# Experts of a routed layer: first product with units on the partitions, two slots at a time, routing weights put on the outputs

### What does this kernel compute?

```python
w = (macro_full[:, :, None] * micro_full).reshape(T, NUM_EXPERTS)   # one group of 2 experts per token
gate = silu(einsum('td,edf->tef', xf, gate_w))                      # 128 -> 256 units, each expert
up = einsum('td,edf->tef', xf, up_w)
h = gate * up
out = einsum('te,tef,efd->td', w, h, down_w)                        # weights w of token and expert
```

### What does the change do?

Slots are padded in pairs: each group is padded to 256 rows, which makes 72 slots, 36 pairs. For a pair, the first layer's weights become the loaded operand and the 256 transposed tokens are streamed, so that its result has units on the partitions and tokens along the row; the second layer takes blocks of it as loaded operand without transposes. The weights of the pair's group are copied by GpSimd into a tile `chosen` at a fixed address, two buffers. The routing weights, which lie per token, are put on the outputs of the two experts by VectorE, which also adds them. ScalarE copies the transposed rows in VectorE's place. A loop body has four pairs, with the first and last body outside the loop, 9 bodies in all.

```diff
@@ -15,8 +15,7 @@
 EXPERTS, FF, RG = 8, 256, 4
 EPG = EXPERTS // RG
 GUW = EPG * 2 * FF
-DNC = EPG * FF // P
-SLOTS = NT + RG
+SLOTS = NT + 2 * RG
 ROW = D + EPG
 SCALE = HD ** -0.5
 EPS_LN, EPS_TOPK, EPS_DEN = 1e-5, 1e-9, 1e-12
@@ -1282,8 +1281,8 @@
                 cur, shift = 1 - cur, 2 * shift
             running = counts[:, cur]
 
-            then(dve.tensor_scalar(padded[:], running[:, NT - 1, :], float(P - 1), None, ALU.add))
-            then(dve.tensor_scalar(padded[:], padded[:], 7, 7, ALU.logical_shift_right, ALU.logical_shift_left))
+            then(dve.tensor_scalar(padded[:], running[:, NT - 1, :], float(2 * P - 1), None, ALU.add))
+            then(dve.tensor_scalar(padded[:], padded[:], 8, 8, ALU.logical_shift_right, ALU.logical_shift_left))
             then(dve.tensor_copy(starts[:, 0], padded[:]))
             then(dve.memset(starts[:, 1, 0:1], 0.0))
             for g in range(1, RG):
@@ -1357,49 +1356,52 @@
 def experts(nc, name, sorted_rows, sorted_out, slot_group, w, identity):
...
     with Phase(nc, name) as ph:
...
+        NR, PAIRS, HALVES = 4, SLOTS // 2, FF // P
+        WIDE = 2 * P
+        rows = ph.sb("rows", [P, NR, 2, ROW], F32)
+        xT = ph.sb("xT", [P, 2, WIDE], F32)
+        chosen = ph.sb("chosen", [P, 2, EPG, 2 * FF], F32)
+        gate = ph.sb("gate", [P, 2, EPG, HALVES * WIDE], F32)
+        hidden = ph.sb("hidden", [P, 2, EPG, HALVES, WIDE], F32)
+        y = ph.sb("y", [P, 2, 2, D], F32)
+        y_part = ph.sb("y_part", [P, 2, 2, D], F32)
+        p_gate = ph.ps("p_gate", [P, EPG, HALVES * WIDE])
+        p_up = ph.ps("p_up", [P, EPG, HALVES * WIDE])
         p_xT = ph.ps("p_xT", [P, 2, SEQ])
...
+        p_y = ph.ps("p_y", [P, 2, 2, EPG, D])
         loaded, stored = ph.sems("loaded", NR), ph.software_sems(2)
...
+        x_turned, xT_ready, gate_ready, up_ready, silu_ready, hidden_ready = (
+            ph.sem(n) for n in ("x_turned", "xT_ready", "gate_ready", "up_ready", "silu_ready", "hidden_ready"))
+        y_ready, y_scaled, y_done = ph.sem("y_ready"), ph.sem("y_scaled"), ph.sem("y_done")
+        rows_by_pair = sorted_rows.rearrange("(s t p) c -> s p t c", t=2, p=P)
+        out_by_pair = sorted_out.rearrange("(s t p) c -> s p t c", t=2, p=P)
+        chosen_ready = ph.sem("chosen_ready")
+        gu = w["gate_up"][:].rearrange("p (g e) f -> p g e f", g=RG)
+        dn = w["down"][:].rearrange("p (g c) d -> p g c d", g=RG)
         block = ph.block()
         def pipeline(eng, body):
             body(0)
...
+            with eng.Fori(1, PAIRS // NR - 1) as i:
                 body(i)
...
+            body(PAIRS // NR - 1)
         def steps(step):
             def body(i):
...
+                for u in range(NR + 1 if isinstance(i, int) and i == PAIRS // NR - 1 else NR):
                     step(i, u)
             return body
         def first(s):
             return isinstance(s, int) and s == 0
...
+        def last_pair(s):
+            return isinstance(s, int) and s == PAIRS - 1
         def past(s):
...
+            return isinstance(s, int) and s == PAIRS
         @block.sync
         def _(sp):
@@ -1407,116 +1409,139 @@
                 s = NR * i + u
                 if past(s):
                     return
...
                 wait(sp, x_turned, s - NR + 1)
...
+                wait(sp, y_done, s - NR + 1)
+                sp.dma_start(rows[:, u, :, :], rows_by_pair[s]).then_inc(loaded[u], 16)
             pipeline(sp, steps(step))
         @block.scalar
         def _(act):
...
             def copy_xT(s, v):
...
+                act.wait_ge(x_turned, s + 1)
+                wait(act, up_ready, EPG * (s - 1))
+                act.copy(xT[:, v, :], p_xT[:, v, 0:WIDE]).then_inc(xT_ready, 1)
+
+            def silu(s, v, e):
+                act.wait_ge(gate_ready, EPG * s + e + 1)
+                wait(act, hidden_ready, EPG * (s - 2) + e + 1)
+                act.activation(gate[:, v, e, :], p_gate[:, e, :], ACT.Silu).then_inc(silu_ready, 1)
             def step(i, u):
                 s = NR * i + u
                 if first(s):
                     copy_xT(0, 0)
...
                 if not past(s):
...
+                    silu(s, u % 2, 0)
+                    if not last_pair(s):
+                        copy_xT(s + 1, (u + 1) % 2)
+                    silu(s, u % 2, 1)
+
+            pipeline(act, steps(step))
+
+        @block.vector
+        def _(dve):
+            def multiply(s, v, e):
+                dve.wait_ge(silu_ready, EPG * s + e + 1)
+                dve.wait_ge(up_ready, EPG * s + e + 1)
+                wait(dve, y_ready, s - 1)
+                dve.tensor_tensor(hidden[:, v, e].rearrange("p h t -> p (h t)"), gate[:, v, e, :], p_up[:, e, :],
+                                  ALU.mult).then_inc(hidden_ready, 1)
+
+            def weigh(i, u):
+                s, v, r = NR * i + u - 1, (u - 1) % 2, (u - 1) % NR
+                dve.wait_ge(y_ready, s + 1)
+                wait(dve, stored[v], 16 * (NR // 2 * i + (u - 1) // 2))
+                for t in range(2):
+                    dve.tensor_scalar(y_part[:, v, t, :], p_y[:, v, t, 0, :], rows[:, r, t, D:D + 1], None,
+                                      ALU.mult).then_inc(y_scaled, 1)
+                for t in range(2):
+                    dve.wait_ge(y_scaled, 2 * s + t + 1)
+                    last = dve.scalar_tensor_tensor(y[:, v, t, :], p_y[:, v, t, 1, :], rows[:, r, t, D + 1:D + 2],
+                                                    y_part[:, v, t, :], ALU.mult, ALU.add)
+                last.then_inc(y_done, 1)
+
+            def step(i, u):
+                s = NR * i + u
+                if not past(s):
+                    multiply(s, u % 2, 0)
                 if not first(s):
...
+                    weigh(i, u)
+                if not past(s):
+                    multiply(s, u % 2, 1)
             pipeline(dve, steps(step))
         @block.gpsimd
         def _(pool):
+            def choose(s, v):
+                group = pool.value_load(slot_group[0:1, bass.ds(2 * s, 1)], min_val=0, max_val=RG - 1)
+                wait(pool, up_ready, EPG * (s - 1))
+                pool.tensor_copy(chosen[:, v], gu[:, group]).then_inc(chosen_ready, 1)
+
             def step(i, u):
                 s = NR * i + u
+                if first(s):
+                    choose(0, 0)
+                if not (past(s) or last_pair(s)):
+                    choose(s + 1, (u + 1) % 2)
                 if not first(s):
...
+                    pool.wait_ge(y_done, s)
+                    pool.dma_start(out_by_pair[s - 1], y[:, (u - 1) % 2]).then_inc(stored[(u - 1) % 2], 16)
             pipeline(pool, steps(step))
             for u in range(2):
...
+                pool.wait_ge(stored[u], 16 * (PAIRS // 2))
         @block.tensor
         def _(pe):
...
+            def turn_x(s, r, i):
+                pe.wait_ge(loaded[r], 16 * (i + 1))
                 wait(pe, xT_ready, s - 1)
...
+                for t in range(2):
+                    last = pe.transpose(p_xT[:, r % 2, t * P:(t + 1) * P], rows[:, r, t, 0:D], identity[:])
+                last.then_inc(x_turned, 1)
+
+            def gate_up(s, v, e):
+                if e == 0:
+                    pe.wait_ge(xT_ready, s + 1)
+                    pe.wait_ge(chosen_ready, s + 1)
+                wait(pe, hidden_ready, EPG * (s - 1) + e + 1)
+                for first_unit, dst, ready in ((0, p_gate, gate_ready), (FF, p_up, up_ready)):
+                    for h in range(HALVES):
+                        last = pe.matmul(dst[:, e, h * WIDE:(h + 1) * WIDE],
+                                         chosen[:, v, e, first_unit + h * P:first_unit + (h + 1) * P], xT[:, v, :],
+                                         start=True, stop=True)
+                    last.then_inc(ready, 1)
+
+            def down(s, group, v, e):
+                pe.wait_ge(hidden_ready, EPG * s + e + 1)
+                if e == 0:
+                    wait(pe, y_done, s - 1)
+                for t in range(2):
+                    for h in range(HALVES):
+                        last = pe.matmul(p_y[:, v, t, e, :], hidden[:, v, e, h, t * P:(t + 1) * P],
+                                         dn[:, group, HALVES * e + h, :], start=(h == 0), stop=(h == HALVES - 1))
                 if e == EPG - 1:
...
+                    last.then_inc(y_ready, 1)
             def body(i):
...
+                ends = isinstance(i, int) and i == PAIRS // NR - 1
+                group = {u: pe.value_load(slot_group[0:1, bass.ds(2 * (NR * i + u), 1)], min_val=0, max_val=RG - 1)
                          for u in range(0 if first(i) else -1, NR)}
                 for u in range(NR + 1 if ends else NR):
                     s = NR * i + u
                     if first(s):
                         turn_x(0, 0, 0)
                     if not past(s):
...
+                        gate_up(s, u % 2, 0)
                     if not first(s):
...
```

(69 more changed lines are left out.)

### What did one profiled run look like?

One profiled execution on the slowest core, in us unless ns is written; L12 is line 12 of the kernel. 1 busy time (PEld: TensorE's weight loads), 2 busy tenths in 40 slices (PEclk: granted clock), 3 DMA queues, 4 the chain that ended last, 5 costly groups with the idle time before them and its releaser, 6 DMA issues. The chain is left out here.

```text
span 3105.7 us, 56577 instructions
## 1 busy us (share of the span) xinstructions
PE 2121.9 (68%) x15328; PEld 1090.5 (35%) x15409; DVE 1722.1 (55%) x3851; ACT 1359.7 (44%) x2593; POOL 658.6 (21%) x1228
## 2 busy tenths in 40 slices
PE   3488888888888611878604479999999861378840
PEld 2212222222222510544402345555555560244420
DVE  6877777777775743222246666665565564222323
ACT  2266666666666300222252246565665520122233
POOL 1300000000000025111173422222222104311135
PEclk9789998998999755898857789999999965689975
DMA  6611110111110011110015722222222101111113
GB/s 211 234 32 32 31 30 27 31 31 31 31 31 11 0 76 44 29 29 27 25 52 197 283 81 76 77 76 77 74 77 79 32 0 33 37 29 28 31 31 91
DMA packets 148920, 190.80 MB, mean 61 GB/s; under 512 B 26112, under 2 KB 116736, under 8 KB 148224
## 3 DMA queue, kind: packets, MB, share of 16 engines
q1 hardware_dynamic: 136320, 164.27, 16.4%
q0 software_dynamic: 12544, 25.85, 2.8%
HBM read 102.03 MB, written 86.45 MB: 61 GB/s over the span
## 5 line engine op out<-in xcount | busy, mean ns | idle before, releaser
L849 DVE TENSOR_REDUCE Aa_neg_max<-Aa_p_max 128x2 f32<-128x1024 f32 x512 | 602.6, 1220 | 196.7 <-PE Aa_p_max L953 196.7
L611 ACT ACTIVATE Ba_probs<-Ba_p_sc 128x512 f32<-128x512 f32 (+3 forms) x768 | 367.7, 493 | 257.5 <-PE Ba_p_sc L659 185.3
L913 ACT ACTIVATE Aa_probs<-Aa_p_two 128x1024 f32<-128x1024 f32 x320 | 327.0, 1022 | 159.9 <-PE Aa_p_two L970 159.9
L981 PE MATMUL Aa_p_ctx<-Aa_probs,Aa_vs 128*32 128x512 f32 x2048 | 309.3, 679 | 0.7 <-ACT Aa_probs L913 0.7
L654 PE MATMUL Ba_p_sc<-Ba_qs,Ba_ks 128*128 128x128 bf16 (+3 forms) x1104 | 254.7, 270 | 26.1 <-DMA Ba_qs<-Ba_max_rows 19.3
L913 ACT ACTIVATE Aa_probs<-Aa_p_one 128x512 f32<-128x512 f32 x384 | 229.3, 597 | 94.5 <-PE Aa_p_one L970 94.5
L953 PE MATMUL Aa_p_max<-Aa_ks,Aa_qs 48*128 48x512 bf16 x1024 | 216.9, 420 | 68.4 <-DVE Aa_neg_max L849 45.1
L527 DVE TENSOR_REDUCE Ba_neg_max<-Ba_p_max 128x1 f32<-128x128 f32 (+3 forms) x512 | 219.2, 483 | 45.7 <-PE Ba_p_max L642 45.1
L532 DVE TENSOR_REDUCE Ba_neg_max<-Ba_p_max 128x2 f32<-128x386 f32 x256 | 142.6, 557 | 165.3 <-PE Ba_p_max L638 162.0
L659 PE MATMUL Ba_p_sc<-m_masks,all_identity_bf 128*128 128x128 bf16 (+1 forms) x1024 | 203.5, 239 | 0.8
L1484 PE MATMUL Fe_p_gu<-all_gate_up,Fe_xT 128*128 x272 | 159.7, 673 | 57.8 <-issue 57.3
(11 more groups left out here) (326 smaller groups left out, 3997.6 us busy)
## 6 DMA issues: line engine op xcount, KB each, us to landing
v_strips<-Bp_strips SPq DMA_DIRECT2D x16, 1280.0 KB, 5.3
Ba_vs<-v_strips SPq DMA_DIRECT2D x64, 320.0 KB, 4.1
Aa_qs<-q_rows SPq DMA_DIRECT2D x128, 96.0 KB, 2.3
Aa_ks<-k_rows SPq DMA_DIRECT2D x128, 96.0 KB, 2.3
k_parts<-Bp_parts SPq DMA_DIRECT2D x16, 480.0 KB, 2.7
Ba_ks<-k_parts SPq DMA_DIRECT2D x64, 120.0 KB
q_rows<-Ap_parts SPq DMA_DIRECT2D x16, 384.0 KB, 2.5
k_rows<-Ap_parts SPq DMA_DIRECT2D x16, 384.0 KB, 2.9
```

The source lines that it names most:

```text
L611: act.activation(probs[:, s % NP, first:end], p_sc[:, s % 2, first:end], ACT.Exp)\
L849: dve.tensor_reduce(neg_max[:, v, :, m], p_max[:, u], AX.X, ALU.max, negate=True)\
L913: act.activation(dst, src, ACT.Exp).then_inc(exps, 1)
L981: last = pe.matmul(p_ctx[VW * j:VW * (j + 1), :], vs[v][:, kt, j, :], probs[:, HG * kt + j, :], start=(kt == 0), stop=(kt == TPB - 1))
```

### What were the times without the change?

| what | value |
|---|---|
| time, median of 3 | 3106.01 us |
| profiled execution: its own time / its span | 3107.5 / 3105.7 us |
| PE (matmul) / PEld (weight load) busy | 2121.9 / 1090.5 us |
| DVE / ACT / POOL busy | 1722.1 / 1359.7 / 658.6 us |
| expert stages in the span | about 1226 to 1544 and 2679 to 2995 us |

### What was expected?

TensorE was taken to bound the expert stages: 199 us of pairs, 47 of turns and 8 of start and end make 254 instead of 318 us; less 5 taken back, twice 59 is 118 us gained: 2988 us, range 2960 to 3045.

### What happened to the run time?

Faster: a run takes 5.9% less time than it did.

The changed kernel takes 2920.44 us, the median of four runs (2916.51 to 2927.13), against 3105.62 us for the kernel before in the same comparison: ratio 0.9406, 95% interval 0.9388 to 0.9424.

What follows compares the result with a forecast made beforehand.

Steps and rivals of the forecast that it cites:

- TensorE bounds the stage: Expert stages: 68 slots at 3.22 us of TensorE work make 219 us of the stage's 318.
- a pair costs 5.5 us: TensorE's warm work in the expert stages: 5.54 us per pair where two slots took 6.44; 36 pairs are 199 us.
- The other engines had room: Expert stages: VectorE's 93 and ScalarE's 82 us stay about as large; GpSimd's copy at most 2.3 us per pair.
- the remaining turns would keep their price: Loop turns of an expert stage: 16 of about 5.9 us become 8 x 5.9 = 47 us, standstill and slow clock together.
- start and end: Edges of each expert stage: some 5 us in the kernel before, 8 us allowed in the changed one.
- 5 us per stage taken back for the first copy and thin waits: Each expert stage: 5 us of the gain taken back for the first weight copy and thin waits.
- A standstill that grows with the instructions of a body: Loop turns: body instructions double, a turn is 9.5 us and the gain about 60 us; no separate chance given.
- A round on GpSimd that holds up each pair: Address read, copy, store delay pairs to 7.5 us: stage about 325 us, kernel 3120 us; slower by over 0.2%: 0.06.

### Why was the prediction wrong, and where it was right?

**The main cause of the 185 us is the loop turn, not the arithmetic.** At each turn of the hardware loop (after a body of four slots before, of four pairs after) TensorE's queue, which reads its instructions and hands matmuls to it, reads five slot groups from SBUF. That takes 3.6 to 3.7 us, and the engine stands still for the part that matmuls handed over beforehand do not cover. With these reads made once ahead of the loop (the matmuls that used them then take the first slot's experts throughout, with the same instructions), the kernel before took 2942.6 us and the changed kernel 2888.4 us. In shares of the kernel before (0.9456, 0.9286, and 0.9406 for the change itself) the turns cost it 5.44%, 169 us, and cost the changed kernel 1.20%, 37 us; each ratio is known to about 0.2%, so these sums are good to some 5 to 9 us. So 132 us of the gain are turns, and the other 53 us are what the two kernels differ by without them. No run took those 53 us apart; by the starts in the timelines, warm matmul work (transposes that are gone, against four more padded slots per stage) makes about 45 us of them.

**Right: TensorE bounds the stage, and a pair costs 5.5 us.** It was forecast that a pair takes 5.54 us of warm work where two slots took 6.44 us, because the same number of columns is streamed and the block transposes go. Measured were 5.46 us; the forecast gain of 20 us per stage in warm work was 22.4 us. The other engines had room, as forecast, though ScalarE's work did not stay at about 82 us: it fell to 58 us.

**Wrong: that the remaining turns would keep their price.** The forecast halved the turns and priced each at the old rate, 8 x 5.9 = 47 us per stage. Measured were 2.23 us per turn, 18 us per stage (and 5.46 us per turn in the kernel before, since start and end took 9.1 us there and not 5). The turns gained 69.6 us per stage instead of 47 us, which is about 45 of the 67 us that the forecast missed. Half as many turns was right; the price of those that remain was not. The step took the standstill as a fixed cost of a turn, though it is what is left of the reads after the work that covers them:

- Before, the last of a body's waits to be met is the one for ScalarE's copy that follows the block transposes. That copy ends at 1445.01 us (first line below), and only the second layer (0.94 us, second line) comes behind the wait. By the time the queue has handed these matmuls over, at 1446.0 us, they are almost done. Nearly all of the reads' 3.6 us are exposed.
- After, there is no such copy. The last wait to be met is the one for the first expert's hidden units, which VectorE finishes at 1299.2 us (third line), when the second expert's first layer and the first expert's second layer are still to run, until about 1302.0 us. The queue comes to the reads at 1300.0 us, and about 2 us of them are covered.
- Putting one wait ahead of the last second-layer product, so that the queue again reaches the reads late, raised the time to 2987.9 us: 64 us, 4.0 us for each of 16 turns, with a standstill of 3.41 us, instead of 1.78 us, at the turn that was read in each.

```profile
1444.42 0.59 ACT L1423 COPY Fe_hT<-Fe_p_hT 128x512 f32<-128x512 f32 x1 [1.65 <-PE Fe_p_hT L1505]
1445.19 1.11 PE L1517 MATMUL Fe_p_y<-all_down,Fe_hT 128*128 x8
```

```profile
1298.52 0.69 DVE L1448 TENSOR_TENSOR Fe_hidden<-Fe_gate,Fe_p_up 128x512 f32<-128x512 f32 x1 [1.93 <-PE Fe_p_up L1512]
```

The Trainium skill, "Perfetto Trace Analysis", section "Sequencer Loop", says that a sequencer pushes engine instructions into a queue for the engine and starts control instructions itself; by that the reads can run while the matmuls handed over before still work. The trace agrees: the reads are recorded on TensorE's queue from 1300.0 us, and its matmuls go on until about 1302.0 us.

**The clock was part of the price.** Windows around one turn of the kernel before, and then of the changed kernel (the last columns are granted clock, DMA share and GB/s; 1.00 is 2.4 GHz, half of it 1.2 GHz):

```profile
1446.10:1449.90 3.80, 0.20 (x2) 0.00 (x1) 0.99 (x3) 0.00 (x0) 0.54 (x1) 0.79 0.13 35
1449.90:1455.70 5.80, 5.78 (x17) 3.61 (x18) 0.39 (x2) 1.18 (x2) 0.00 (x0) 0.55 0.00 0
```

```profile
1302.10:1303.90 1.80, 0.06 (x1) 0.00 (x0) 0.07 (x1) 0.00 (x0) 1.04 (x1) 1.00 0.40 125
1303.90:1309.50 5.60, 5.56 (x35) 5.16 (x36) 2.46 (x6) 1.57 (x3) 0.71 (x1) 1.00 0.01 3
```

Before, the slot after this standstill of 3.63 us ran at a clock of 0.55 and took 5.82 us (1449.92 to 1455.74) instead of 3.22 us. Over the 5.7 us from the first matmul, 11 of the 32 turns showed such a fall (0.50 to 0.55) and 12 a smaller one (0.70 to 0.74); at nine the clock stayed at 1.00. After a standstill of 1.8 us the clock stayed at 1.00 here, and it fell (to 0.70 and 0.71) at one of the eight turns of each stage. Shortening the standstill therefore saved more than its own length: the standstill of 1.78 us is 1.85 us shorter than that of 3.63 us, and a turn cost 3.23 us less in the mean.

**Wrong, but smaller: 5 us per stage taken back for the first copy and thin waits.** Start and end took 8.4 us, as much as the sum already held (8 us); the first copy of the weights is done while the rows are loaded. The forecast also put start and end of the kernel before at 5 us where they took 9.1, so it counted 8 us per stage as lost here where 0.7 us were gained: about 17 us of the miss.

**The rivals named beforehand did not come.** A standstill that grows with the instructions of a body was the reason for the upper part of the forecast's range. The reads take the same 3.6 to 3.7 us though a body has twice the matmuls, and with one read per stage no standstill is left at the turns of the first stage in either kernel. A round on GpSimd that holds up each pair was the way to a slower kernel: its copy takes 1.04 us and runs a pair ahead. The profile does name that copy as what ended the standstill at seven turns of the first stage (12.2 us). But with TensorE's reads taken out alone, and GpSimd's reads and copies left in place, no standstill remains. The copy named at the turn from 1302.2 to 1303.94 us, the second of these lines, is the fourteenth of the stage and so fills the weights of the pair after; the body starts with the thirteenth pair, whose copy is the first line and ended at 1297.5 us.

```profile
1296.45 1.04 POOL L1480 COPY Fe_chosen<-all_gate_up 128x1024 f32 x1
1302.35 1.04 POOL L1480 COPY Fe_chosen<-all_gate_up 128x1024 f32 x1 [0.40 <-issue]
```

Whether the kernel before would gain as much if its reads were moved into the middle of a body, behind work already handed over, was not tried.

### What carries over to other kernels?

A standstill at a loop turn is not a fixed price: look in the records of the engine's own queue for what runs there, and for when it starts compared with the last work handed over. Here its length is the time to hand over the last matmuls after the body's last wait is met (1.0 us before, 0.8 us after), plus the time of the control instructions (five address reads, 3.6 to 3.7 us), less the work still to run when that wait is met (1.1 us before, 2.8 us after): about 3.5 us and 1.7 us, where 3.63 and 1.78 us were measured. So where a wait stands can weigh more than removed matmuls: one added wait cost 64 us here, and all that the change gained apart from the turns was 53 us. And where the clock falls after a standstill, price its fall with it: 3.63 us of standstill cost 5.46 us per turn in the mean.

### What did the runs show that was not expected?

- One address read costs TensorE's queue about 0.73 us (five in 3.6 to 3.7 us), of which the load itself is 0.30 us; the rest is register work and gaps. Five of them at each of 32 turns (16 in each of two stages), with the fallen clock behind them, were 5.4% of the time of the kernel before.
- A releaser named by the profile can be a bystander: GpSimd's copy was named for 12.2 us in the first stage and held nothing up.
